# SSM angles and rates as outer products on TensorE ahead of the branch, with the sums, B weights and preparation order rearranged

## What was changed

The new class Shared loads the rates first and does, before any engine branches, the exponentials of the rates, a split of rate and angle step into high and low parts, and six outer products (two matmuls each) of them with a grid of step numbers, into six PSUM banks; the first six weight pieces are loaded ahead of the branch too. VectorE and ScalarE take angles and magnitudes from those banks. Before, transposed rates were multiplied by step numbers elementwise on VectorE and GpSimd. The sums leave PSUM in two copies of 128x512, one on VectorE and one on ScalarE, and go out in four stores (before: eight copies of 16x128 and one store). B weights are split into high and low while being put in order, before they are turned, so that each turning job needs one copy, on VectorE for even and on ScalarE for odd jobs, in two PSUM banks of their own; before, each needed one copy on ScalarE and one operation on VectorE. Four chunks stand before the sums, seven in the plan. The loop over tiles keeps its instructions.

```diff
-EARLY = 7
+EARLY = 4
...
+ANGLES_A, ANGLES_E, ANGLES_B, TIMES_MAG, PACKED_C = 4, 8, 17, 18, 32
...
+    def sync(self, sp):
...
+        sp.dma_start(self.dt_raw[:, :], self.log_dt.rearrange("(h o) -> h o", o=1)).then_inc(sem("rates_in"), 16)
+        sp.dma_start(self.prm[:, 0, :], self.log_A_real).then_inc(sem("rates_in"), 16)
+        sp.dma_start(self.prm[:, 1, :], self.A_imag).then_inc(sem("rates_in"), 16)
+        sp.dma_start(self.ad_i[:, :], self.adapters.partition_broadcast(P)).then_inc(sem("adapters_in"), 16)
+        sp.dma_start(self.c_raw[:, :, :], self.C).then_inc(sem("params_in"), 16)
+        sp.dma_start(self.len_i[:, :], self.lengths.rearrange("(b o) -> b o", o=1)).then_inc(sem("params_in"), 16)
+        for fc in range(2):
+            for kind, (rows, size, src) in enumerate(self.turn_sources(fc, features(fc)[1])):
+                self.stage_load(sp, KINDS * fc + kind, rows, size, src)
+        sp.dma_start(self.d_all[:, :], self.D.partition_broadcast(P)).then_inc(sem("d_in"), 16)
...
+    def gpsimd(self, pool):
+        sem = self.sem
...
+        pool.iota(self.grid_f[:, 0:a], [[0, H], [NB, NA]], base=0, channel_multiplier=0,
+                  allow_small_or_imprecise_dtypes=True).then_inc(sem("grid"), 1)
+        pool.iota(self.grid_f[:, a:b], [[0, H], [1, NB]], base=0, channel_multiplier=0,
+                  allow_small_or_imprecise_dtypes=True).then_inc(sem("grid"), 1)
+        pool.wait_ge(sem("grid"), 1)
...
+    def scalar(self, act):
+        sem = self.sem
+        act.wait_ge(sem("rates_in"), 48)
+        act.activation(self.dt_t[:, :], self.dt_raw[:, :], ACT.Exp).then_inc(sem("rates_exp"), 1)
+        act.activation(self.prm[:, 2, :], self.prm[:, 0, :], ACT.Exp).then_inc(sem("rates_exp"), 1)
+    def vector(self, dve):
+        sem = self.sem
+        def doubled(k):
+            return self.pack[:, k, :].rearrange("p (d n) -> p d n", n=N)
+        def both(ap):
+            return ap.unsqueeze(1).to_broadcast([H, 2, N])
+        dve.wait_ge(sem("rates_exp"), 2)
+        dve.tensor_scalar(doubled(0), both(self.prm[:, 1, :]), self.dt_t[:, 0:1], 1.0 / TWO_PI, ALU.mult, ALU.mult)\
+            .then_inc(sem("rate_step"), 1)
+        dve.tensor_scalar(doubled(1), both(self.prm[:, 2, :]), self.dt_t[:, 0:1], -1.0, ALU.mult, ALU.mult)\
+            .then_inc(sem("rate_step"), 1)
+        dve.wait_ge(sem("rate_step"), 2)
+        dve.tensor_copy(self.pack_hi[:, :, :], self.pack[:, 0:2, :]).then_inc(sem("rate_step"), 1)
+        dve.wait_ge(sem("rate_step"), 3)
+        dve.tensor_tensor(self.pack_lo[:, :, :], self.pack[:, 0:2, :], self.pack_hi[:, :, :].bitcast(F32),
+                          ALU.subtract).then_inc(sem("rate_step"), 1)
...
+        dve.tensor_scalar(self.apart[:, :], ad_range[:, 2:3], float(WINDOW), None, ALU.is_ge)\
+            .then_inc(sem("apart_ready"), 1)
+    def tensor(self, pe):
+        sem = self.sem
+        pe.wait_ge(sem("rate_step"), 4)
+        pe.wait_ge(sem("grid"), 4)
+        def outer(bank, k, i, name):
+            part = self.grid[:, i * L:(i + 1) * L]
+            pe.matmul(bank[:, :], self.pack_hi[:, k, :], part, start=True, stop=False)
+            pe.matmul(bank[:, :], self.pack_lo[:, k, :], part, start=False, stop=True).then_inc(sem(name), 1)
+        outer(self.banks[0], 0, 0, "angles")
+        outer(self.banks[1], 0, 1, "angles")
+        outer(self.banks[4], 1, 0, "rates")
+        outer(self.banks[2], 0, 2, "angles")
+        outer(self.banks[5], 1, 1, "rates")
+        outer(self.banks[6], 1, 2, "rates")
...
-            def blocks(first):
-                return [("B", first + k) for k in range(4)]
-            self.plan = weights[0:2] + [("K",), ("O", 0, 0), ("O", 0, 1), ("U", 0), ("B", 0), ("B", 1), weights[2],
-                                        ("U", 1), ("B", 2), ("B", 3), weights[3]] + \
-                [("O", n, o) for n, o in ((1, 0), (2, 0), (2, 1), (1, 1))] + [("A", 0), ("A", 1), ("T", 0), ("F",)] + \
-                [("C", 0), ("T", 1)] + blocks(4) + [("D", 0), ("U", 2), ("T", 2), ("C", 1)] + blocks(8) + \
-                [("D", 1), ("U", 3), ("T", 3), ("C", 2)] + blocks(12) + \
-                [("D", 2), ("C", 3), ("B", 16), ("B", 17), ("D", 3), ("R",)] + turned
+            def blocks(first, n):
+                return [("B", first + k) for k in range(n)]
+            w = weights
+            self.plan = [("O", 0), ("K",), w[0]] + blocks(0, 2) + [("O", 1)] + blocks(2, 2) + [w[1]] + \
+                blocks(4, 4) + [("U", 0), ("O", 2)] + blocks(8, 4) + [("U", 1), w[2]] + blocks(12, 6) + \
+                [("A", 0), ("A", 1), w[3], ("T", 0), ("T", 1), ("F",), ("C", 0), ("D", 0), ("U", 2), w[4], ("T", 2),
+                 ("C", 1), ("D", 1), ("U", 3), ("T", 3), w[5], ("C", 2), ("D", 2), ("X", 0), ("C", 3), ("D", 3),
+                 ("X", 1), w[6], ("X", 2), ("X", 3), ("R",)]
...
-                    bank = self.k_bank[n % 2] if n < JOB_BANKS else self.down_ps[n % JOB_BANKS]
-                    pieces = [(self.ordered_b(2 * m + o)[0:BQ, 4 * g + i].rearrange("p a r -> p (a r)"),
+                    bank = self.k_bank[len(jobs) % 2]
...
-        for fc in range(FC):
-            if fc == FC - 1:
-                sp.wait_ge(sem("kernel_ready"), 1)
-                sp.dma_start(self.kernel_dram.ap()[:, 0:PAD], self.zeros[:, :]).then_inc(sem("stored"), 16)
-                sp.dma_start(self.kernel_dram.ap()[:, PAD:KROW].rearrange("h (a b) -> a h b", b=NB), self.k_sb[:, :, :])\
-                    .then_inc(sem("stored"), 16)
-            load_turn(fc, features(fc)[1])
-            if fc == 1:
-                sp.dma_start(self.resid[:, :, :], self.x[:, 0:ht, :]).then_inc(sem("x_first"), 16)
-            if fc == 5 and self.stacked:
...
+        for fc in range(2):
+            load_turn(fc, features(fc)[1], KINDS - 1)
+        sp.dma_start(self.resid[:, :, :], self.x[:, 0:ht, :]).then_inc(sem("x_first"), 16)
+        if self.stacked:
+            for m, b in enumerate((self.B_gate, self.B_up)):
+                rows = b[0, window].rearrange("a (q i) r -> q a i r", i=RANK)
+                for part in (slice(0, EVEN), slice(EVEN, BQ)):
+                    sp.dma_start(self.stage_b[m][part], rows[part]).then_inc(sem(f"b_in{m}"), 16)
+            sp.dma_start(self.stage_bd[:], self.B_down[0, window].rearrange("a (p i) r -> p a i r", i=HQ))\
+                .then_inc(sem("b_in2"), 16)
+            for m, a in enumerate((self.A_gate, self.A_up)):
+                sp.dma_start(self.stage_a[:, m, :], a[0, window].rearrange("a r h -> (a r) h"))\
+                    .then_inc(sem(f"a_in{m}"), 16)
+        sp.wait_ge(sem("padded"), self.PADDED)
+        sp.dma_start(self.kernel_dram.ap()[:, 0:PAD], self.zeros[:, :]).then_inc(sem("stored"), 16)
+        for fc in range(2, EARLY + 2):
+            load_turn(fc, P)
+        sp.wait_ge(sem("kernel_ready"), 1)
+        rows = self.kernel_dram.ap()[:, PAD:KROW].rearrange("(g j) (a b) -> j a g b", j=SUMS, b=NB)
+        for j in range(SUMS):
+            sums = self.k_sb[2 * NA * j:2 * NA * j + NA, :, :].rearrange("p o (g j b) -> p (o g) j b", j=SUMS, b=NB)
+            sp.dma_start(rows[j], sums[:, :, j, :]).then_inc(sem("stored"), 16)
+        load_turn(EARLY + 2, P)
         sp.wait_ge(sem("stored"), 16 * self.KERNEL_DMAS)
-        for j in range(ht):
+        for j in range(self.nx):
             load_toep(0, j, j)
+        for fc in range(EARLY + 3, FC):
+            load_turn(fc, P)
+            if nx + fc - EARLY - 3 < ht:
+                j = nx + fc - EARLY - 3
+                load_toep(0, j, j)
...
-        pool.wait_ge(sem("dve_step"), TURNED_E)
-        mag = self.powers[:, 2, :].rearrange("p (h k) -> p h k", k=NK)
-        pool.tensor_tensor(mag, self.packT[:, 1, :].unsqueeze(2).to_broadcast([P, H, NK]),
-                           self.steps[:, :].unsqueeze(1).to_broadcast([P, H, NK]), ALU.mult)\
-            .then_inc(sem("pool_step"), 1)
-        ang_s = self.powers[:, 0, :].rearrange("p (h k) -> p h k", k=NK)
-        pool.wait_ge(sem("act_step"), 6)
-        pool.tensor_tensor(ang_s, ang_s, mag, ALU.mult).then_inc(sem("pool_step"), 1)
...
+            for m in range(2):
+                self.put_in_order(pool, m)
...
+        pool.wait_ge(sem(f"order_hi{m}"), 1)
+        first, second = (self.order[m][o] for o in range(2))
+        pool.tensor_copy(first[:, :, WINDOW, :], first[:, :, WINDOW - 1, :].bitcast(F32))\
+            .then_inc(sem(f"ordered{m}0"), 1)
+        pool.tensor_copy(second[:, :, 0:4, :], first[:, :, 0:4, :].bitcast(F32)).then_inc(sem(f"ordered{m}1"), 1)
...
-        act.wait_ge(sem("params_in"), 16 * self.PARAM_DMAS)
-        act.activation(self.dt_t[:, :], self.dt_raw[:, :], ACT.Exp).then_inc(sem("act_step"), 1)
-        act.activation(prm[:, 2, :], prm[:, 0, :], ACT.Exp).then_inc(sem("act_step"), 1)
-        act.wait_ge(sem("consts"), self.CONSTS)
+        act.wait_ge(sem("rate_step"), 2)
```

(174 more changed lines are left out.)

397 lines of the change are left out of this document (194 added, 203 removed).

## What the kernel has to compute

```python
# layer 0: an SSM convolution along the last axis, x is (128, 32, 512)
dt = exp(log_dt)                                   # (32,)
A = -exp(log_A_real) + 1j * A_imag                 # (32, 64)
dtA = A * dt[:, None]
Cs = Cc * (exp(dtA) - 1.0) / A
K = 2.0 * einsum('hn,hnl->hl', Cs, exp(dtA[:, :, None] * arange(512))).real
x = x + (causal_conv(x * mask, K) + x * mask * D[:, None]) * mask
# layer 1: a gated MLP with a LoRA adapter a(b) in 2..6 for each of the 128 rows
gate = x @ W_gate.T + SCALE * (x @ A_gate[a].T) @ B_gate[a].T      # 512 -> 1376
up   = x @ W_up.T   + SCALE * (x @ A_up[a].T)   @ B_up[a].T
act  = silu(gate) * up
x = x + act @ W_down.T + SCALE * (act @ A_down[a].T) @ B_down[a].T
```

## Where the time went without the edit

| | before |
|---|---|
| time, median of 3 runs | 1085.85 us (1083.92 to 1087.52) |
| profiled execution: its own time / its span | 1083.73 us / 1081.9 us |
| busy: PE (matmul) | 1038.2 us, 96% |
| busy: DVE (VectorE) | 540.9 us, 50% |
| busy: ACT (ScalarE) | 417.6 us, 39% |
| busy: POOL (GpSimd) | 68.7 us, 6% |
| chain of waits | PE 92%, DVE 3%, DMA 2%, ACT 1% |
| HBM read / written | 27.14 MB / 8.47 MB |

### Its profile

How to read it: one execution, slowest core, us unless ns; L and a number is a source line. 1 busy time by engine, 2 the same in 40 slices (tenths; PEclk the granted TensorE clock), 3 DMA queues, 4 the chain that set the end, 5 groups by cost and what they waited for, 6 DMA issues and landing times.

```text
span 1081.9 us, 12976 instructions
## 1 busy us (share of the span) xinstructions
PE 1038.2 (96%) x4843; PEld 856.7 (79%) x4843; DVE 540.9 (50%) x725; ACT 417.6 (39%) x638; POOL 68.7 (6%) x62
## 2 busy tenths in 40 slices
PE   3669999999999999999999999999999999999997
PEld 3566888878887888878887888878888788878886
DVE  6876344464445544473445644374444645354333
ACT  4655333353225332353334533254233543244231
POOL 3600000000000000000000100001000100000000
PEclk9898999999999999999999999999999999999999
DMA  5921010020000200020100200010100201000001
GB/s 177 231 64 36 1 40 1 1 78 14 25 0 0 78 19 19 0 78 0 39 0 0 78 19 19 0 48 29 39 0 0 78 1 38 0 0 40 1 1 39
DMA packets 23172, 35.94 MB, mean 33 GB/s; under 512 B 4046, under 2 KB 11018, under 8 KB 22122
## 3 DMA queue, kind: packets, MB, share of 16 engines
q1 hardware_dynamic: 23146, 35.62, 10.8%
HBM read 27.14 MB, written 8.47 MB: 33 GB/s over the span
## 4 chain that ended last, share of the span: by engine, by line
PE 92%; DVE 3%; DMA 2%; ACT 1%; issue 0%; SPq 0%; DVEq 0%; ACTq 0%
PE ring L1242 17%; PE ring L1243 17%; PE ring L1244 17%; PE ring L1311 8%; PE down L1242 7%; PE down L1243 7%; PE down L1244 7%; PE td L1243 2%; PE td L1244 2%; PE td L1242 2%; PE ring L1272 1%; PE down L1366 1%; PE ring L1259 1%; DMA stage<-in_L_cond_W_gate 1%; DVE b L805 1%
## 5 line engine op out<-in xcount | busy, mean ns | idle before, releaser
L1242 PE MATMUL ring<-xT_hi,wgs_hi 128*128 128x512 f32 x704 | 278.3, 395 | 0.6 <-DVE silu L1082 0.6
L1243 PE MATMUL ring<-xT_lo,wgs_hi 128*128 128x512 f32 x704 | 274.6, 390 | 0.0
L1244 PE MATMUL ring<-xT_hi,wgs_lo 128*128 128x512 f32 x704 | 274.2, 389 | 0.0
L1082 DVE TENSOR_TENSOR silu<-silu,ring 128x512 f32<-128x512 f32 (+1 forms) x88 | 60.5, 687 | 259.0 <-PE ring L1311 257.5
L673 ACT CAST act_hi<-silu 128x512 fp32r<-128x512 f32 (+1 forms) x88 | 54.6, 620 | 264.6 <-DVE silu L1082 264.6
L1242 PEld LDWEIGHTS ring<-xT_hi,wgs_hi 128*128 128x128 f32 x704 | 132.6, 188 | 30.2 <-issue 2.0
L1244 PEld LDWEIGHTS ring<-xT_hi,wgs_lo 128*128 128x128 f32 x704 | 132.1, 188 | 28.1
L1243 PEld LDWEIGHTS ring<-xT_lo,wgs_hi 128*128 128x128 f32 x704 | 132.3, 188 | 26.5
L1242 PE MATMUL down<-wds_hi,act_hi 128*128 128x512 f32 (+1 forms) x352 | 138.5, 394 | 0.0
L1243 PE MATMUL down<-wds_lo,act_hi 128*128 128x512 f32 (+1 forms) x352 | 137.3, 390 | 0.0
L1244 PE MATMUL down<-wds_hi,act_lo 128*128 128x512 f32 (+1 forms) x352 | 137.2, 390 | 0.0
(11 more groups left out here) (186 smaller groups left out, 1176.1 us busy)
## 6 DMA issues: line engine op xcount, KB each, us to landing
toep<-kernel_rows SPq DMA_DIRECT2D x32, 256.0 KB, 3.8
x_in<-in_x SPq DMA_DIRECT2D x28, 256.0 KB, 3.4
out_x<-resid SPq DMA_DIRECT2D x7, 1024.0 KB, 4.5
stage<-in_L_cond_W_gate SPq DMA_DIRECT2D x10, 256.0 KB, 4.0
stage<-in_L_cond_W_up SPq DMA_DIRECT2D x10, 256.0 KB, 4.5
stage<-in_L_cond_W_down SPq DMA_DIRECT2D x10, 256.0 KB, 5.1
resid<-in_x SPq DMA_DIRECT2D x1, 1024.0 KB, 7.3
out_x<-resid SPq DMA_DIRECT2D x4, 256.0 KB, 2.2
```

Of the source, the lines that this page charges most:

```text
L1082: dve.tensor_tensor(silu, silu, self.bank(t, ("u", fc))[0:rows, 0:tok], ALU.mult)\
L1242: pe.matmul(out, lh, rh, start=start, stop=False)
L1243: pe.matmul(out, lh, rl, start=False, stop=False)
L1244: return pe.matmul(out, ll, rh, start=False, stop=stop)
```

## Timing with the edit

The edit hardly moved the run time (+0.35%).

The changed kernel takes 1088.47 us (median of 6, 1087.34 to 1090.75) against 1085.33 us of the kernel before beside it (6 runs): a ratio of 1.0035, 95% interval 1.002 to 1.0051, so it is slower by 3.1 us. Forecast were 1072.5 us and a gain.

A forecast was written before the change was run, and what follows sets the result against it. TensorE was taken to bound the loop from 87 us on, so only the preparation could move: 15 - 7 + 4 + 1.5 = 13.5 us saved, giving 1072.5 us, range 1064 to 1080.

The forecast's parts named there:

- The loop does not change: From 87 us to the end: TensorE busy 988.8 of 994.9 us, its instructions unchanged, shifting one for one with the preparation.
- The sums at 28 to 30 us, 15 us gained: In the preparation: the sums, starting at 44.4 us before, would start at 28 to 30, held by the fourth chunk's loads.
- What follows the sums slides forward with them, at a net price of 1.5 us: Between sums and loop: 7 us lost for three chunks, 4 us gained on turning jobs, 1.5 us on a chunk load.
- three chunks moved behind the sums: Behind the sums: 13 matmuls of 275 ns per chunk, 10.7 us of TensorE time, part in existing gaps, 7 us lost.
- turning jobs that need one copy instead of two operations: VectorE in the preparation: nine copies replace 18 second operations of 0.8 us, 7 us less, 4 us on the chain.
- a hidden load: In the preparation: the chunk load that ended a 4.7 us wait would mostly hide, gaining 1 to 2 us.
- The way to the other side: Seven late chunks wait 4.7 us each; strict order, two banks; preparation ends near 91 us, kernel about 1090; slower: chance 0.03.

## Review

### Why the prediction was wrong

**The loop does not change: right.** From the first LoRA product to the end it took 994.9 us before and 995.7 after. Only the preparation moved.

**The sums at 28 to 30 us, 15 us gained: too much by 4 us.** They moved from 44.4 to 33.5 us, by 10.9. I had them held by the loads of the fourth chunk. They were held by the order of TensorE: the small transposes for the factors waited until 27.7 us for VectorE, which had begun behind the branch only at 12.9 us, and chunks 2 and 3 (5.6 us) stood behind them in program order.

**What follows the sums slides forward with them, at a net price of 1.5 us: this is the step that failed.** From the sums to the first LoRA product the kernel took 42.6 us before and 57.4 after, 14.8 us more. I had put 7 us for three chunks moved behind the sums, 4 us in our favour for turning jobs that need one copy instead of two operations, and 1.5 us for a hidden load. The runs split the 14.8 us:

- Three chunks moved behind the sums: 10.55 us instead of 7 (52.35 us against 41.8, with the old interleaving in both runs). TensorE was busy for 6.15 us of it; in the run with four chunks ahead it waited 4.7 us behind the sums for weight loads. The forecast had started from 3.6 us for a chunk, 13 times the mean length of a matmul, and taken off what would fall into gaps. But matmuls overlap: its own row has TensorE busy for 6.9 us with 52 of them, 1.7 us for a chunk and 5.2 us for three instead of 10.7. So the working was too high in TensorE's time and left out the waits for loads.
- The order and the banks of the turning jobs, at nothing in the forecast: 5.05 us (57.4 against 52.35), the collision told below among it.
- All the rest, the forecast's 4 and 1.5 us in our favour among it: 0.8 us (42.6 against 41.8).

The jobs' price was read from VectorE's busy time and not from where the plan puts them. Before, 14 of the 18 stood between the SSM products; the change puts all 18 ahead of them, in two PSUM banks, where a job waits for the copy of the one two before it (1.4 to 1.7 us for a pair). Between the SSM products four jobs lengthened a step from 2.3 to 3.5 us, 0.3 us for each.

**Main cause: the new plan.** With the kernel as changed but nearly the old interleaving and banks and seven chunks ahead of the sums, it took 1078.8 us, 0.59% less than the kernel before (0.9941, 0.9921 to 0.9962), where the change as made took 0.35% more. The preparation ended at 82.9 us there, at 90.9 us in the change and at 87.0 before. So the rest of the change, outer products and one copy for each job among it, is worth some 4 us of the preparation, and the plan takes back 8. Its SSM stretch was 19.6 us with 14 jobs in it and 20.0 us in the change, with three chunks in their place. With the old interleaving and still four chunks ahead, the loop started at 84.55 us and the ratio was 0.9998: the order and banks of the jobs carry 4 to 5 us of the plan's price, the three chunks behind the sums a net 1.6 us by the traces and more by the times. There the sums came 8.9 us earlier than with seven chunks and the loop started 1.6 us later, so the start of the sums by itself does not set the pace: the chunks have to be turned anyway.

**The collision: not foreseen.** The plan has VectorE subtract for B weights just when GpSimd multiplies the first tile by its mask. The subtraction took 6.09 us instead of 1.41, TensorE stood idle for 6.3 us, and from 50.3 to 61.8 us its clock was granted at 0.52, the 1.2 GHz level; a chunk then took 2.44 us instead of 1.4. With GpSimd's multiplies made to wait until the subtraction was done, the stretch behind the sums was 4.2 us shorter and the kernel took 1084.4 us (1.0003, 0.9989 to 1.0017). This alone brings back most of what the change lost against the kernel before. It is not shown that the collision and the order of the jobs are two costs that add up. With the old order the subtraction takes 6.10 us too, but TensorE's long wait is for GpSimd's first multiply (5.1 and 4.85 us) and not for a turning job, so the 4 to 5 us of the order and the 4 us of the collision may be in part the same. A run made to remove both ran into a stall of 6.0 us for the copy of the sums and took 1083.5 us, so it does not decide. In the Trainium skill, SBUF — State Buffer, section "SBUF: two separate sides", VectorE instructions with two SBUF inputs and GpSimd instructions that read SBUF share one port pair, and whichever comes second is blocked. The trace agrees that they slow each other (6.09 against 1.41 us, and 5.92 against 4.97 for the four multiplies), and where nothing followed GpSimd's 86x1024 copy it agrees on who is blocked: with the copy recorded first by 0.26 us the subtraction took 2.05 us and the copy 1.23, with the subtraction first by 0.28 us they took 1.41 and 2.02. In the collision it does not: the subtraction is again recorded first, by 0.29 us (43.48 against 43.77), and GpSimd's small copy ahead of both lies as it did there, but the copy took 1.03 us, the multiplies ran from 44.78 to 50.70, one behind the other, and the subtraction ended only at 49.57. Here the measurement decides: what changed the outcome was that the multiplies stood directly behind the copies. Why that is so, no run shows.

**The order of two steps on VectorE.** The plan also puts the first ordering ahead of the copy of the sums, for which TensorE waits 3.1 us; with two orderings ahead it waited 6.0 us, with none 0.85.

**The way to the other side: its time was right, its main reason was not.** I named 91 us and about 1090 for seven late loads at 4.7 us each, together with the strict order and only two banks for the turning jobs; measured were 90.9 and 1088.5 us. Order and banks did count. But the queue stood still for 24.1 us and TensorE waited only 1.2 us for loads, and with the reads moved back in the queue the stretch behind the sums stayed at 57.3 us (1.0015, 0.9998 to 1.0032). That the number fits so closely is luck.

**What stays open:** with the old interleaving, seven chunks ahead of the sums beat four by 0.57%, about 6 us (4.4 us by the medians), where the two profiled executions are 1.7 us apart; whether the gains of removing the collision and of restoring the order add up; and how much of the 1.2 us by which the engines' start behind the branch varies is due to the loads.

### What to carry to other kernels

When work is moved out of the way of one milestone, follow it to its new place: here the sums came 10.9 us earlier, but the loop waits for chunks, jobs and SSM steps together, and jobs that cost 0.3 us each between the SSM products cost 0.7 to 0.85 us each ahead of them. Matmuls overlap, so their price is the busy time of the row, not count times mean length. Small jobs that go to and fro between TensorE and a copy belong between long products; the runs that placed them there also spread them over four other banks, and what each of the two is worth was not measured. Before a wide operation with two SBUF inputs is put on VectorE, look in the timeline at what GpSimd does at that time, and at what TensorE will wait for: an idle time of 6 us was followed by 11 us at half clock.

### What the runs showed of the hardware

- An 86x1024 subtraction on VectorE with both inputs in SBUF took 1.41 to 1.42 us where it was recorded just before an 86x1024 copy on GpSimd (the copy took 2.02 to 2.03 us), 2.05 us where the copy was recorded first (the copy took 1.22 to 1.23 us), and 6.09 to 6.10 us where four 128x512 multiplies followed the copies directly, in every run that had them so. No run has the subtraction with GpSimd idle.
- After TensorE had been idle for 6.3 us, it ran for 11.5 us at a mean granted clock of 0.52, though it was busy for 9.42 us of them. After 3.5 us of idle time, with the multiplies held back, it ran at 0.51 for 5.8 us; after 3.1 us, in the changed kernel, at full clock.
- Behind the branch GpSimd began 1.0 us after the flag, ScalarE and VectorE only 5.0 to 6.2 us after it, with the loads ahead; with the loads behind, 4.6 to 4.8 us.
